# A new order of the first stage, and GpSimd in place of VectorE for the rest of W_gnn

## The diff under test

TensorE multiplies W_in by Wq and Wk (and the bias likewise) at the start of its program, ahead of the counts. `turn_x(1)` moves from ahead of the first `support` product to behind the first `qk` product, and the first `support` product waits for its operands part by part. GpSimd subtracts the four pieces of the rest of W_gnn in place of VectorE. ScalarE takes a square root on `eps` early, into a new tile, and the roots of the first three tiles move back. On VectorE the small constants move ahead of the wait for the list, the rests of W_qk move ahead of the count, and the second tile's moments and normalisation move behind the starts.

```diff
--- before.py
+++ after.py
@@ -141,6 +141,7 @@
         spread = sb("spread", [P, T])
         rstd = sb("rstd", [P, T])
         eps = sb("eps", [P, 1])
+        early_root = sb("early_root", [P, 1])
 
         q_buf = sb("q_buf", [P, 4, D // 2])
         q_red = sb("q_red", [P, T, 3, NH])
@@ -501,6 +502,10 @@
             pool.wait_ge(S("first_rows"), 1)
             pool.memset(first_rows[0:2, 0:SL], 1.0).then_inc(S("first_rows"), 1)
 
+            for c in range(C):
+                pool.wait_ge(S("w_gnn_hi"), c + 1)
+                nc.gpsimd.tensor_tensor(w_gnn_lo[:, c, :], w_gnn[:, c, :], w_gnn_hi[:, c, :].bitcast(F32), ALU.subtract
+                                        ).then_inc(S("w_gnn_lo"), 1)
             pool.wait_ge(S("starts"), 1)
             for dst_sb, table in ((dst_w, dst), (src_w, src), (wgt_w, edge_weight)):
                 for i in range(BG):
@@ -529,6 +534,21 @@
                 ins.then_inc(filled[turn[use][0]], 1)
 
 
+            pe.wait_ge(S("two_in"), 32)
+            pe.wait_ge(S("w_in_t_in"), 16)
+            for m in range(C):
+                view = pt(("w_qk", m))[:].rearrange("p (k n) -> p k n", k=2)
+                for p in range(C):
+                    last = mm(view[:, :, 2 * SL * p:2 * SL * (p + 1)], w_in_t[:, p, P * m:P * m + P],
+                              two_qk[:].rearrange("p k h s -> p k (h s)"), start=True, stop=True)
+                end(last, ("w_qk", m))
+
+            pe.wait_ge(S("b_in_in"), 16)
+            view = pt("b_qk_row")[:].rearrange("p (k n) -> p k n", k=2)
+            for p in range(C):
+                last = mm(view[0:1, :, 2 * SL * p:2 * SL * (p + 1)], b_in_col[:, p:p + 1],
+                          two_qk[:].rearrange("p k h s -> p k (h s)"), start=True, stop=True)
+            end(last, "b_qk_row")
             pe.wait_ge(S("list_hot"), 1)
             for c in range(EC):
                 if c % HALF == 0:
@@ -558,21 +578,6 @@
                           count_sb[:, LOW:LW], start=True, stop=True)
             end(last, "start")
 
-            pe.wait_ge(S("two_in"), 32)
-            pe.wait_ge(S("w_in_t_in"), 16)
-            for m in range(C):
-                view = pt(("w_qk", m))[:].rearrange("p (k n) -> p k n", k=2)
-                for p in range(C):
-                    last = mm(view[:, :, 2 * SL * p:2 * SL * (p + 1)], w_in_t[:, p, P * m:P * m + P],
-                              two_qk[:].rearrange("p k h s -> p k (h s)"), start=True, stop=True)
-                end(last, ("w_qk", m))
-
-            pe.wait_ge(S("b_in_in"), 16)
-            view = pt("b_qk_row")[:].rearrange("p (k n) -> p k n", k=2)
-            for p in range(C):
-                last = mm(view[0:1, :, 2 * SL * p:2 * SL * (p + 1)], b_in_col[:, p:p + 1],
-                          two_qk[:].rearrange("p k h s -> p k (h s)"), start=True, stop=True)
-            end(last, "b_qk_row")
             wait_drained(pe, "b_qk_row")
             pe.wait_ge(S("const"), 3)
             end(mm(pt("b_qk")[:], ones[0:1, :], b_qk_row[:], start=True, stop=True), "b_qk")
@@ -611,26 +616,38 @@
                                                q_buf[:, t % 4, P * h:P * h + P], ident[:])
                 end(last, ("q_t", t))
 
-            def project(use, t, w_hi, w_lo, first):
+            def project(use, t, w_hi, w_lo, first, parts_ready=None):
 
                 pairs = [(x_t_hi[:, t % 2], w_hi), (x_t_lo[t % 2], w_hi), (x_t_hi[:, t % 2], w_lo)]
                 for i, (x_part, w_part) in enumerate(pairs):
                     for c in range(C):
+                        if parts_ready:
+                            parts_ready(i, c)
                         last = mm(pt(use)[:], x_part[:, c, :], w_part[:, c, :], start=(first and i == c == 0),
                                   stop=(i == 2 and c == C - 1))
                 end(last, use)
+
+            def first_ready(i, c):
+                if i == 0:
+                    pe.wait_ge(S("w_gnn_hi"), c + 1)
+                elif i == 2:
+                    pe.wait_ge(S("w_gnn_lo"), c + 1)
+                elif c == 0:
+                    wait_drained(pe, ("x_t", 0))
 
             for t in range(T):
                 if t == 2:
                     turn_edges()
                 adj_signal(slot_groups(3 * t))
-                wait_drained(pe, ("x_t", t))
                 wait_free(pe, ("support", t))
                 if t == 0:
-                    pe.wait_ge(S("w_gnn_lo"), C)
-                if t + 1 < T:
-                    turn_x(t + 1)
-                project(("support", t), t, w_gnn_hi, w_gnn_lo, True)
+                    pe.wait_ge(S("x_t_hi"), 1)
+                    project(("support", t), t, w_gnn_hi, w_gnn_lo, True, first_ready)
+                else:
+                    wait_drained(pe, ("x_t", t))
+                    if t + 1 < T:
+                        turn_x(t + 1)
+                    project(("support", t), t, w_gnn_hi, w_gnn_lo, True)
                 if t == 5:
                     wait_free(pe, "covered")
                     pe.wait_ge(S("covered"), 1)
@@ -645,6 +662,8 @@
                     pe.wait_ge(S("pick_b"), 3)
                 mm(pt(("qk", t))[:], pick_b[:], b_parts[:], start=True, stop=False)
                 project(("qk", t), t, w_qk_hi, w_qk_lo, False)
+                if t == 0:
+                    turn_x(1)
                 adj_signal(slot_groups(3 * t + 2))
                 if t >= 2:
                     turn_q(t - 2)
@@ -913,17 +932,18 @@
                                      ).then_inc(S("spread"), 1)
 
             act.wait_ge(S("eps"), 1)
-            root(0)
+
+            nc.scalar.activation(early_root[:], eps[:], ACT.Sqrt, bias=eps[:]).then_inc(S("early_root"), 1)
             for c in range(C):
                 act.wait_ge(S(f"w_gnn_in{c}"), 16)
                 cp(w_gnn_hi[:, c, :], w_gnn[:, c, :]).then_inc(S("w_gnn_hi"), 1)
-            round_x(0)
-            root(1)
             for m in range(C):
                 wait_filled(act, ("w_qk", m))
                 cp(w_qk_hi[:, m, :], pt(("w_qk", m))[:]).then_inc(S("w_qk_hi"), 1)
-            root(2)
+            root(0)
             drain("b_qk_row", b_qk_row[:], pt("b_qk_row")[0:1, :])
+            round_x(0)
+            root(1)
             wait_filled(act, "b_qk")
             cp(b_parts[:], pt("b_qk")[:]).then_inc(S("b_round"), 1)
 
@@ -959,7 +979,7 @@
                 groups(3 * t + 1)
                 groups(3 * t + 2)
                 if t == 0:
-                    for k in range(3, T):
+                    for k in range(2, T):
                         root(k)
                 if t >= 2:
                     drain_q_t(t - 2)
@@ -1123,17 +1143,26 @@
             tt, ts, tr = nc.vector.tensor_tensor, nc.vector.tensor_scalar, nc.vector.tensor_reduce
             v.memset(eps[:], EPS).then_inc(S("eps"), 1)
             as_pairs = lambda flat: flat.rearrange("p (n two) -> p n two", two=2)
+            v.wait_ge(S("iota_i"), 2)
+            link(nc.vector.tensor_copy(iota_h[:], iota_i[:, 0:P]))
+            link(nc.vector.tensor_copy(part_f[:], part_i[:]))
+            ts(low_i[:, 0:1], part_i[:], float(BY_LOW), None, ALU.mult)
+            link(ts(block_f[:, 0:1], part_f[:], 0.0, None, ALU.add))
+            ts(block_f[:, 1:2], part_f[:], float(GR), None, ALU.add)
+            link(ts(low_i[:, 1:2], low_i[:, 0:1], 16, None, ALU.logical_shift_right))
+            ts(base_f[:], block_f[:], float(KR), None, ALU.mult)
+            link(nc.vector.scalar_tensor_tensor(out=low_f[:], in0=low_i[:, 1:2], scalar=float(-LOW), in1=part_f[:],
+                                                op0=ALU.mult, op1=ALU.add))
+            link(ts(low_mask[:], iota_h[:, 0:LOW], low_f[:], None, ALU.is_equal))
             v.wait_ge(S("dst_in"), 16)
             ts(hi_i[:], dst_all[:], float(BY_HIGH), None, ALU.mult)
             link(ts(lo_i[:], dst_all[:], float(BY_BLOCK), None, ALU.mult))
             ts(hi_i[:], hi_i[:], 20, None, ALU.logical_shift_right)
             link(ts(lo_i[:], lo_i[:], 16, None, ALU.logical_shift_right))
             nc.vector.tensor_copy(hi_h[:], hi_i[:].unsqueeze(2).to_broadcast([EP, EC, 2]))
-            nc.vector.scalar_tensor_tensor(out=lo_h[:], in0=hi_i[:].unsqueeze(2).to_broadcast([EP, EC, 2]),
-                                           scalar=float(-LOW), in1=lo_i[:].unsqueeze(2).to_broadcast([EP, EC, 2]),
-                                           op0=ALU.mult, op1=ALU.add)
-            v.wait_ge(S("iota_i"), 2)
-            link(nc.vector.tensor_copy(iota_h[:], iota_i[:, 0:P]))
+            link(nc.vector.scalar_tensor_tensor(out=lo_h[:], in0=hi_i[:].unsqueeze(2).to_broadcast([EP, EC, 2]),
+                                                scalar=float(-LOW), in1=lo_i[:].unsqueeze(2).to_broadcast([EP, EC, 2]),
+                                                op0=ALU.mult, op1=ALU.add))
             tt(hot_hi[:].rearrange("p e (n two) -> p e n two", two=2),
```

(50 more changed lines are left out.)

## The computation

```python
xn = _layernorm(x)
support = xn @ W_gnn                                   # float32
gnn = segment_sum(support[src] * w[:, None], dst, N) + b_gnn
x_mid = (xn @ W_in + b_in).reshape(B, N, 8, 64).transpose(0, 2, 1, 3)
q = softmax(x_mid @ Wq, axis=-1); k = softmax(x_mid @ Wk, axis=-2)
v = x_mid @ Wv
mix = (q @ (k^T @ v)).reshape(N, 512) @ W_out + b_out
x = x + gnn + mix
x = x + ffn(_layernorm(x))      # pooled gates choose 2 of 8 experts
```

## Where the time went without the edit

| what | value |
|---|---|
| time, median of 3 runs | 318.75 us (318.56 to 318.9) |
| the profiled execution's own time | 316.09 us |
| its span | 314.4 us |
| PE busy | 287.8 us (92%) |
| VectorE (DVE) busy | 231.1 us (74%) |
| ScalarE (ACT) busy | 142.1 us (45%) |
| GpSimd (POOL) busy | 14.6 us (5%) |
| chain that ended last | PE 60%, DVE 26%, ACT 5%, DMA 4%, issue 4% |
| granted TensorE clock, mean | 0.994 |

### Its profile

One profiled execution on the slowest core, in us unless ns is written; L12 is line 12 of the kernel. 1 busy time (PEld: TensorE's weight loads), 2 busy tenths in 40 slices (PEclk: granted clock), 3 DMA queues, 4 the chain that ended last, 5 costly groups with the idle time before them and its releaser, 6 DMA issues.

```text
span 314.4 us, 5515 instructions
## 1 busy us (share of the span) xinstructions
PE 287.8 (92%) x2124; PEld 225.9 (72%) x2124; DVE 231.1 (74%) x477; ACT 142.1 (45%) x250; POOL 14.6 (5%) x33
## 2 busy tenths in 40 slices
PE   0889988999999899999998999999996999999993
PEld 0868756777778465578686888888884788878882
DVE  4899999988889689827841599998777435436775
ACT  0554333323333451332222449896585268553432
POOL 6072000000000000001000000000000000000000
PEclk9999999999999999999999999999999799999999
DMA  7960003395567956399948800000000450001222
GB/s 214 373 209 24 0 0 60 41 124 87 105 116 127 125 135 133 69 141 149 92 101 192 320 2 0 1 0 3 0 0 0 146 190 0 2 0 67 70 101 92
DMA packets 43945, 28.37 MB, mean 90 GB/s; under 512 B 34644, under 2 KB 36079, under 8 KB 43919
## 3 DMA queue, kind: packets, MB, share of 16 engines
q1 hardware_dynamic: 42095, 26.45, 39.4%
q10 hardware_dynamic: 1344, 1.18, 1.3%
q0 software_dynamic: 480, 0.39, 0.6%
HBM read 19.20 MB, written 8.81 MB: 89 GB/s over the span
## 4 chain that ended last, share of the span: by engine, by line
PE 60%; DVE 26%; ACT 5%; DMA 4%; issue 4%; SPq 0%; DVEq 0%; ACTq 0%
PE bank L769 11%; PE bank L844 9%; PE bank L867 8%; PE bank L704 6%; PE bank L602 5%; PE bank L619 4%; DVE hot_space L1266 3%; DVE hot_space L1262 2%; PE bank L803 2%; DVE x_t_lo L1192 2%; DVE xn L1155 2%; DMA adj_space<-adjacency 2%; DVE stats L1149 2%; PE bank L691 2%; DMA adjacency<-stage 2%
## 5 line engine op out<-in xcount | busy, mean ns | idle before, releaser
L878 ACT COPY stage<-bank 125x500 f32<-125x500 f32 x25 | 14.4, 576 | 56.1 <-PE bank L602 56.1
L602 PEld LDWEIGHTS bank<-hot_space 128*128 128x128 bf16 x750 | 21.2, 96 | 13.2 <-issue 13.1
L602 PE MATMUL bank<-hot_space 128*128 128x50 bf16 x750 | 23.0, 183 | 4.6 <-DVE hot_space L1266 4.6
L769 PE MATMUL bank<-sup_hi,a_hi 128*128 128x512 f32 x60 | 23.9, 398 | 0.0
L769 PE MATMUL bank<-sup_hi,a_lo 128*128 128x512 f32 x60 | 23.4, 391 | 0.0
L769 PE MATMUL bank<-sup_lo,a_hi 128*128 128x512 f32 x60 | 23.4, 390 | 0.0
L1266 DVE TENSOR_TENSOR hot_space<-hot_space,wgt_b 128x1500 bf16<-128x1500 bf16 x25 | 23.3, 934 | 0.0
L1262 DVE TENSOR_TENSOR hot_space<-key_h,iota_h 128x1280 bf16<-128x1280 f16 x25 | 20.5, 819 | 0.0
L704 PE MATMUL bank<-xn,x_space 128*128 128x512 f32 x40 | 18.8, 605 | 0.1
L691 PE MATMUL bank<-sup_hi,rows_hi 128*128 128x512 f32 x40 | 16.3, 408 | 1.2 <-DVE rows_lo L1374 1.2
L1561 DVE TENSOR_TENSOR hid_lo<-hid,hid_hi 128x512 fp32r<-128x512 f32 (+1 forms) x12 | 7.2, 603 | 13.8 <-ACT hid_hi L1093 13.7
(11 more groups left out here) (264 smaller groups left out, 699.5 us busy)
## 6 DMA issues: line engine op xcount, KB each, us to landing
adj_space<-adjacency SPq DMA_DIRECT2D x9, 625.0 KB, 7.4
adjacency<-stage SPq DMA_DIRECT2D x25, 218.8 KB
x_sb<-in_x SPq DMA_DIRECT2D x10, 256.0 KB, 8.4
out_y<-x_a SPq DMA_DIRECT2D x7, 256.0 KB
w_in_t<-in_w_in_turned ACTq DMA_DIRECT2D x1, 1024.0 KB, 8.3
adj_space<-in_L_gnn_weight SPq DMA_DIRECT2D x4, 256.0 KB, 8.0
adj_space<-in_L_mix_W_out SPq DMA_DIRECT2D x1, 1024.0 KB, 8.4
w_in_sb<-in_L_mix_W_in SPq DMA_DIRECT2D x1, 1024.0 KB, 7.0
```

The costliest lines, as they stand in the source:

```text
L602: last = mm(pt(("adj", g))[:, SPAN * i:SPAN * (i + 1)], hot_row[:, g % RING, i], hot_col[:, g % RING, k, i], start=(k == 0), stop=(k == 2))
L769: mm(pt(("out", m))[:], a[:, k, :], sup[:, k, :], start=(k == 0 and i == 0), stop=False)
L878: cp(out_ap, in_ap).then_inc(drained[turn[use][0]], 1)
```

## Measured

The edit cost 2.6% of the run time.

The changed kernel takes 326.47 us (median of 4 runs, 325.77 to 328.02) against 318.65 us before: 7.8 us longer, ratio 1.0263 with a 95% interval of 1.0212 to 1.0314. The profiled execution of the changed kernel has a span of 324.9 us. The one of the kernel before was quick for that kernel (316.09 us, span 314.4 us), so the two profiles lie 10.5 us apart and not 7.8 us.

The account below looks back on a forecast made before the run. VectorE was taken to set the pace in the first 54 us. Some 3 us less work on it, but two waits, put the first softmax at 36.4 instead of 29.98 us; that shift of about 6 us gave 324.7 us (320.5 to 327.5).

Parts of the forecast that it names:

- VectorE's program gets some 3 us shorter: First 54 us: rests of W_gnn (1.79 us) go to GpSimd, constants and table load into idle time; VectorE gains some 3 us.
- The counts would wait behind the products: TensorE's start: counts follow the W_in products, running from near 15.3 to 19.7 us, 6.5 us later than before.
- The term that was mis-sized: TensorE's products of W_in, after the second small load lands at 10.45 us, were taken to last 3.84 us.
- VectorE would idle for about 6 us up to the counts: VectorE stops at the count with only rests of W_qk and one normalisation to do meanwhile, idling about 6 us.
- The first `support` product at about 22.2 us: On TensorE, the first support product was to start at about 22.2 us, as before (22.03 us).
- A second wait of VectorE behind the transposed second tile: Transpose follows the first qk product, ending near 28 us; VectorE waits for the tile's rest, ending near 29.8, not 23.7 us.
- The last figure: VectorE's first softmax of q was to start near 36.4 us instead of 29.98 us, after seven moments.
- The shift would stay to the end: After the first softmax of q the work is the same, so the shift of about 6 us goes on to the end.
- the gathers would stay hidden: The later gathers stay hidden, since VectorE asks for them late as well; no size given.
- The way to the other side: In the loop TensorE, some 3 us late, sets the pace; VectorE's delay is made up; 317 us, chance of faster 0.09.
- That step: First support product starts as before, so the second tile's transpose behind qk delays the softmax from 29.98 to 36.4 us.

## Review

### Why the prediction was right, and where it was off

The main cause of the loss is the new order of the first stage. In the kernel before VectorE set the pace there. In the changed kernel all of TensorE's work of the stage, the counts too, stands behind a load that lands at 10.28 us, and VectorE waits 12.60 us, instead of 0.95 us, for TensorE and ScalarE before the first softmax of q. One move is enough for the whole of the loss: with only TensorE's products of W_in put ahead of the counts, the kernel took 326.91 us against 318.36 us, as much as the change. GpSimd's part is not in it: with the old order and GpSimd making the rest of W_gnn, the kernel took 318.26 us against 318.36 us. The order has more than one hold on VectorE, though, and they don't add: in the changed kernel, putting the counts back ahead did not help (328.58 us), turning the second tile earlier gave back 2.75 us, and and both together no more than that (323.71 us). With both put back the kernel still took 4.88 us more than the kernel before. By the programs that is the new order of VectorE and ScalarE, and the products of W_in, which still stand ahead of the first tile's transpose; no run tested these by themselves.

- VectorE's program gets some 3 us shorter: right. Its waits rose by 11.65 us and the first softmax came 8.61 us later, which leaves 3.0 us of work gone. Its part from GpSimd was not a gain to be had on its own: with the rest of W_gnn alone moved to GpSimd, 2.4 us less work on VectorE gave nothing, because longer waits (1.12 us) and instructions that ran longer (1.00 us on one, 0.24 us on another) took it up.
- The counts would wait behind the products, from 15.3 us to 19.7 us: right in kind, 17.57 to 21.99 us in the trace. The term that was mis-sized is the products of W_in, taken at 3.84 us from the kernel before. They took 6.49 us, as TensorE started them after 10 us of idleness; with products of no use ahead of them they took 3.84 us again. The Trainium skill says in "TensorE: Matmul & The Clock Gate", section "What's actually happening", that "the default state is throttled, and activity releases the throttle". This trace agrees by the durations, 6.49 against 3.84 us; the granted clock of that stretch is printed as 1.00 and does not show it.
- VectorE would idle for about 6 us up to the counts: 8.08 us (2.29, 3.92 and 1.87). The excess is that same term: with TensorE kept at work before the load it idled 5.33 us there.
- The first `support` product at about 22.2 us, as in the kernel before: 24.44 us, late by that term.
- A second wait of VectorE behind the transposed second tile: right, 2.65 us. The `qk` product ended near 30.5 us instead of 28 us, the rest of the tile at 32.27 us instead of 29.8 us, and the softmax came at 38.51 us instead of 36.4 us. All three carry the 2.3 us of the late counts on. The last figure was 0.4 us too high by its own terms: 6.24 us lie between the rest of the tile and the softmax, which makes 36.0 us from 29.8 us.
- The shift would stay to the end, and the gathers would stay hidden: right. The last lot of the adjacency was copied 8.92 us later, and VectorE never waited for a gather.
- The time: 326.47 us; 324.7 us was forecast, with 320.5 to 327.5 us as the range. The way to the other side, that TensorE sets the pace in the loop and the delay of VectorE is made up, did not happen: the last lot came 8.92 us later, no less than the softmax.
- As the first `support` product was to start on time, the forecast laid the delay of the softmax on the place of the second tile's transpose alone. That step was too simple. With the transpose put ahead of the first `qk` product the kernel took 323.72 us, 2.75 us less: the tile itself is normalised late, at 28.12 us in the changed kernel (27.24 and 0.88) and at 27.67 us with the transpose moved, because VectorE comes late out of its earlier waits. The late counts and the late second tile overlap, too: the products put first, alone, moved the first softmax by 8.53 us, and the rest of the new order without that move by 10.58 us, of which about 3.2 us fell into a stretch at a granted clock of 0.57 to 0.59.

### What to carry to other kernels

Work moved ahead in an engine that follows its program in order must be ready ahead, too: a block placed first but fed by a load that lands at 10.28 us makes everything behind it wait, and here that was the work the pacing engine lived on. Putting back one such move need not bring the time back, where other moves make the same engine wait. To judge a new order, add up the waits of the pacing engine up to a fixed point of its program, before and after. In the five kernels with the new programs of VectorE and ScalarE that sum, less 3.0 to 3.2 us of work taken out, was the shift. With GpSimd's part alone it was not, as some of VectorE's instructions ran longer. Duration rows taken from behind other work don't hold where the engine comes from idleness.

### What the runs showed of the hardware

- TensorE's first 32 product records took 6.49 us after idleness and 3.84 us after 6.85 us of work, at a printed granted clock of 1.00 in both. They come in four groups of eight. ScalarE's roundings, each released by one group, show the pace: those of the second to the fourth group started 1.70 and 1.01 us apart, against 0.90 and 0.89 us in the kernel before. So the third group ran at little more than half the pace of then and the last nearly at full pace, and the printed clock is no proof of pace at the start of an execution.
- Within the first 50 us the kernel before had a granted clock of 1.00 throughout. The changed kernel had 0.50 from 33.1 to 36.0 us, the lower of the two levels (1.2 and not 2.4 GHz), after TensorE had idled 2.23 us, and 0.54 from 43.2 to 46.9 us, after 2.19 us. These dips lay off the chain, which ran through VectorE then. With the second tile turned earlier it was 0.66 from 25 to 30 us, where the changed kernel had 1.00, although TensorE had worked without a wait since 10.29 us in both.
- In the changed kernel GpSimd took 4.95 us to subtract four pieces of 128 by 512, 1.24 us each. In the kernel before VectorE took 1.79 us for three on the chain, 0.60 us each.
- In the kernel before with only the rest of W_gnn moved to GpSimd, an instruction of VectorE on 125 by 2 elements took 1.17 us instead of 0.17 us beside GpSimd's subtraction. GpSimd started at 12.97 us and took 5.08 us for four pieces, so by an even split, an estimate, its third piece ended near 16.78 us, and the small instruction ended at 16.85 us. The Trainium skill, in "SBUF — State Buffer", section "SBUF: two separate sides", calls the port pair that the two engines share "an exclusive lock, not a bandwidth split", which a VectorE instruction of certain kinds or a GpSimd instruction holds for its whole length; the trace agrees with its 1.00 us. Not every instruction of VectorE was held: the next one, a subtraction on 128 by 512, took 0.68 us beside GpSimd's fourth piece, as in the kernel before.
